# Eight transformer batches on one core: another order of the pipeline, with the residual parked in DRAM

### What does this kernel compute?

```python
x = x + attn_a(layernorm(x))   # 16 heads share one 16-wide query/key; values have 256 channels
x = x + ffn(layernorm(x))      # 256 -> 704 -> 256: silu(gate) * up, then down
x = x + attn_b(layernorm(x))   # latents (64 and 128 wide), 16 heads of 16 + 32 rotary channels, causal
x = x + ffn(layernorm(x))      # the same weights

def ffn(x):
    gate, up = fp4_linear(x, w_gate), fp4_linear(x, w_up)
    return fp4_linear(silu(gate) * up, w_down)
```

### What does the change do?

Group 3 now takes X steps, so only the very first group 0 has M steps. The first attention moves to phase 0, the first feed-forward to phases 1 (six tiles) and 2 (two tiles), the latents to phase 2, project(0) to the head of phase 3. The second feed-forward of the batch before runs in phases 2 (two tiles) and 3 (six); in the last batch, in phases 0, 1 and 2 with two, four and two. Each part does its own moments and normalisation of its tiles. Since XU is done long before XV is needed, it is written to DRAM in phase 3 (`park`) and read into XV in phase 0 (`fetch`); `moved`, the copy from XU to XV, goes away. The output is stored by pairs of tiles.

```diff
-XU_FIRST, XV_FIRST = 3, 8
+FRONT_FF = {1: (0, 1, 2, 3, 4, 5), 2: (6, 7)}
+BACK_FF = {2: (0, 1), 3: (2, 3, 4, 5, 6, 7)}
+LAST_FF = {0: (0, 1), 1: (2, 3, 4, 5), 2: (6, 7)}
...
-    steps = [("M", i) for i in range(n_x if g == 0 else 0)] + [("N", 0)]
+    steps = [("M", i) for i in range(n_x if maxima else 0)] + [("N", 0)]
...
-        while g < 3 and x < n_x and x * (n_e - E_ALONE - E_LAST) < n_x * (i + 1 - E_ALONE):
+        while ahead and x < n_x and x * (n_e - E_ALONE - E_LAST) < n_x * (i + 1 - E_ALONE):
...
         def tasks(n, old, new):
-            if n == 0:
-                return ([OUT_B] if old else []) + [project_group(1)] + \
-                    ([feed_forward(XV, XV_PARTS[0], True)] if old else [])
-            if n == 1:
-                return ([feed_forward(XV, XV_PARTS[1], False)] if old and XV_PARTS[1] else []) + \
-                    [project_group(2)] + ([ATT_A] if new else [])
-            if n == 2:
-                return [project_group(3)] + ([feed_forward(XU, XU_PARTS[0], True)] if new else [])
-            return [feed_forward(XU, XU_PARTS[1], False), LATENTS, project_group(0)] if new else []
+            todo = [OUT_B] if n == 0 and old else []
+            if n < 3 or new:
+                todo.append(project_group((n + 1) % 4))
+            if new:
+                if n == 0:
+                    todo.append(ATT_A)
+                if n in FRONT_FF:
+                    todo.append(feed_forward(XU, FRONT_FF[n]))
+                if n == 2:
+                    todo.append(LATENTS)
+            if old:
+                back = BACK_FF if new else LAST_FF
+                if n in back:
+                    todo.append(feed_forward(XV, back[n], len(FRONT_FF.get(n, ())) if new else 0, False, n == 0))
+            return todo
...
             for n in range(4):
-                run_phase(eng, 4 + n, n, tasks(n, False, True), library)
+                run_phase(eng, 4 + n, (n, n == 0, True), tasks(n, False, True), library)
             with eng.Fori(1, NB - 1):
                 for n in range(4):
-                    run_phase(eng, 8 + n, n, tasks(n, True, True), library)
+                    run_phase(eng, 8 + n, (n, False, True), tasks(n, True, True), library)
             for n in range(4):
-                run_phase(eng, 12 + n, n, tasks(n, True, False), library)
+                run_phase(eng, 12 + n, (n, False, n < 3), tasks(n, True, False), library)
...
+            def store_back(b, tiles, base=0):
+                for j in range(0, len(tiles), 2):
+                    sp.wait_ge(d_added, base + j + 2)
+                    store_y(b, tiles[j:j + 2])
+                sp.wait_ge(stored, 16 * (len(tiles) // 2))
+
+            def park(b):
+                sp.dma_start(residual_d[bass.ds(b, 1), :, :].rearrange("a p n -> p (a n)"),
+                             XU[:, :, :].rearrange("p t c -> p (t c)")).then_inc(parked, 16)
+
+            def fetch(b):
+                sp.dma_start(XV[:, :, :].rearrange("p t c -> p (t c)"),
+                             residual_d[bass.ds(b, 1), :, :].rearrange("a p n -> p (a n)")).then_inc(fetched, 16)
...
             def group_phase(p, n, old, new, b):
                 extras()
-                if n == 1:
+                if n == 0:
                     if old:
-                        if XV_PARTS[1]:
-                            sp.wait_ge(d_added, len(XV_PARTS[1]))
-                        store_y(b - 1)
-                    sp.dma_start(XV[:, :, :], XU[:, :, :]).then_inc(moved, 16)
-                    sp.wait_ge(moved, 16)
+                        fetch(b - 1)
                     if new:
                         load_x(b + 1)
+                if n == 3 and new:
+                    park(b + 1)
                 if n < 3 or new:
                     stack((n + 1) % 4)
+                back = (BACK_FF if new else LAST_FF) if old else {}
+                if n in back:
+                    base = len(FRONT_FF.get(n, ())) if new else 0
+                    store_back(b - 1, back[n], base)
...
                 sp.wait_ge(extras_in, 16 * 5)
                 close(p)
```

More of the change, by code:

```diff
@@ L113, with group_steps @@
 DOWN_LENGTH = 0.1
-XU_FIRST, XV_FIRST = 3, 8
+FRONT_FF = {1: (0, 1, 2, 3, 4, 5), 2: (6, 7)}
+BACK_FF = {2: (0, 1), 3: (2, 3, 4, 5, 6, 7)}
+LAST_FF = {0: (0, 1), 1: (2, 3, 4, 5), 2: (6, 7)}
 WT_START, WT_STEP = 20.0, 1.3
-def group_steps(g):
+def group_steps(maxima, ahead):
     n_e = n_x = G * NCH
-    steps = [("M", i) for i in range(n_x if g == 0 else 0)] + [("N", 0)]
+    steps = [("M", i) for i in range(n_x if maxima else 0)] + [("N", 0)]
     x = 0
@@ L132, in group_steps, with ff_times @@
     return steps, times
[L135 to L148, removed]
+GROUP_STEPS = {(m, x): group_steps(m, x) for m in (False, True) for x in (False, True)}
+def ff_times(tiles, base, alone):
+    ev, n, h0, p0 = [], 2 * len(tiles), 2 * base, base // 2
+    at, pair = {}, [1.7, 2.7]
+    ev += [(0.0, "moments", p0), (1.15, "norm", p0)]
+    t = 4.2
     for k in range(n):
@@ L151, in ff_times @@
         t += 1.0
-        if first and k in (1, 5):
+        if k in (1, 5):
             pair.append(t)
[L154 to L158, removed]
+            t += 1.0 if len(pair) <= len(tiles) // 2 else 0.0
+    for p in range(len(tiles) // 2):
+        ev += [(pair[p], "pair", p0 + p), (pair[p] + 0.2, "pairscale", p0 + p), (pair[p] + 0.9, "pairpool", p0 + p),
+               (pair[p] + 1.4, "xt", p0 + p), (pair[p] + 1.5, "xtcopy", p0 + p)]
     for k in range(n):
-        ev += [(at[k] + GATE_AT, "gate", k), (at[k] + UP_AT, "up", k), (at[k] + TANH_AT, "tanh", k), (at[k], "h", k),
-               (at[k] + 0.65, "hscale", k), (at[k] + 0.85, "hpool", k),
-               (at[k] + HT_AT, "ht", k), (at[k] + HTC_AT, "htcopy", k)]
+        i = h0 + k
+        ev += [(at[k] + GATE_AT, "gate", i), (at[k] + UP_AT, "up", i), (at[k] + TANH_AT, "tanh", i), (at[k], "h", i),
+               (at[k] + 0.65, "hscale", i), (at[k] + 0.85, "hpool", i),
+               (at[k] + HT_AT, "ht", i), (at[k] + HTC_AT, "htcopy", i)]
         if k % 2:
-            ev += [(at[k] + DOWN_AT[alone], "down", k // 2), (at[k] + ADD_AT[alone], "add", k // 2)]
+            ev += [(at[k] + DOWN_AT[alone], "down", i // 2), (at[k] + ADD_AT[alone], "add", i // 2)]
     return sorted(ev), t + 1.7
@@ L325, in build @@
         xn_ready = psem("xn_ready")
+        l_moments = psem("l_moments")
+        lxn_ready = psem("lxn_ready")
+        lxt_psum = psem("lxt_psum")
+        lxt_ready = psem("lxt_ready")
         xt_psum = psem("xt_psum")
@@ L352, in build @@
         o_added = psem("o_added")
+        a_added = psem("a_added")
         xmax_ready = psem("xmax_ready")
@@ L461, in down_bank, with maxima_done, feed_forward @@
             return PS[:, 2, :] if alone else B7
[L463 to L473, removed]
+        def maxima_done(maxima, kind, i):
+            return i + 1 + (G * NCH if kind == "X" and maxima else 0)
+        OUT_B, LATENTS, ATT_A = ("out_b", (True,), 10.5), ("latents", (), 24.0), ("att_a", (), 54.0)
         def project_group(g, beside=True):
             return ("project", (g, beside), 14.5)
-        def feed_forward(xb, tiles, first, alone=False):
-            return ("ff", (xb, tiles, first, alone), ff_times(tiles, first, alone)[1])
+        def feed_forward(xb, tiles, base=0, alone=False, summed=False):
+            return ("ff", (xb, tiles, base, alone, summed), ff_times(tiles, base, alone)[1])
         def tasks(n, old, new):
-            if n == 0:
-                return ([OUT_B] if old else []) + [project_group(1)] + \
-                    ([feed_forward(XV, XV_PARTS[0], True)] if old else [])
-            if n == 1:
-                return ([feed_forward(XV, XV_PARTS[1], False)] if old and XV_PARTS[1] else []) + \
-                    [project_group(2)] + ([ATT_A] if new else [])
-            if n == 2:
-                return [project_group(3)] + ([feed_forward(XU, XU_PARTS[0], True)] if new else [])
-            return [feed_forward(XU, XU_PARTS[1], False), LATENTS, project_group(0)] if new else []
+            todo = [OUT_B] if n == 0 and old else []
[13 more added lines that the diff above has]
+            return todo
         def run_phase(eng, p, group, todo, library):
@@ L499, in run_phase @@
             stretch = 1.0
-            if isinstance(group, int) and todo:
-                stretch = T_TIMES[group][-1] / sum(STRETCH[task] * length for task, _, length in todo)
-                stretch = min(stretch * (LAST_STRETCH if group == 3 else 1.0), MOST_STRETCH)
+            if isinstance(group, tuple) and todo:
+                times = GROUP_STEPS[group[1:]][1]
+                stretch = min(times[-1] / sum(STRETCH[task] * length for task, _, length in todo), MOST_STRETCH)
             side, t0, before = [], 0.0, None
@@ L509, in run_phase @@
             main = []
-            if isinstance(group, int) and "attend" in library:
```

(127 more changed lines are left out.)

39 lines of the change are left out of this document (24 added, 15 removed).

### Where does the old version spend its time?

The page is one execution under the profiler, slowest core; times in us unless marked ns, Lnnn a source line. Parts: engine busy times, 40 slices in busy tenths (PEclk is TensorE's granted clock), DMA queues, the critical chain, the costliest instruction groups (busy, mean ns, idle before and its releaser), DMA issues.

```text
span 4385.7 us, 59116 instructions
## 1 busy us (share of the span) xinstructions
PE 3312.0 (76%) x21180; PEld 1748.2 (40%) x21180; DVE 2759.3 (63%) x6518; ACT 1540.9 (35%) x3108; POOL 1747.1 (40%) x2542
## 2 busy tenths in 40 slices
PE   5558876788768877688776887678886788778876
PEld 3323443343434444344343443344343443434324
DVE  6844584856749566584656747486583856749437
ACT  2214333333324433233333333333333333324342
POOL 2621262633526244261533515354261633526216
PEclk8779898899979998799888999889997898979887
DMA  2022101121020210202102111112101121020210
GB/s 61 1 60 65 37 4 37 34 65 37 3 64 7 65 37 3 70 1 65 37 3 71 39 39 28 37 34 65 37 3 37 34 65 37 3 70 1 71 24 10
DMA packets 96908, 160.62 MB, mean 37 GB/s; under 512 B 13904, under 2 KB 33232, under 8 KB 95568
## 3 DMA queue, kind: packets, MB, share of 16 engines
q1 hardware_dynamic: 94704, 155.76, 14.1%
q10 hardware_dynamic: 1888, 0.84, 0.1%
HBM read 81.05 MB, written 58.72 MB: 32 GB/s over the span
## 4 chain that ended last, share of the span: by engine, by line
PE 33%; DVE 27%; POOL 15%; issue 11%; ACT 7%; DMA 5%; SPq 1%; POOLq 0%; ACTq 0%; DVEq 0%; another core or an unknown queue 0%
DVE NM L1474 8%; POOL HQ L756 4%; PE PS L1003 3%; PE PS L814 3%; DMA BIG<-content_parts_d 3%; PE PS L1076 3%; PE PS L1138 3%; PE PS L849 3%; PE PS L944 2%; PE PS L850 2%; POOL SC L750 2%; ACT XN L1226 2%; DVE ST L1380 2%; PE PS L1135 2%; PE PS L832 2%
## 5 line engine op out<-in xcount | busy, mean ns | idle before, releaser
L1214 ACT ACTIVATE BIG<-PS 128x512 f32<-128x512 f32 (+3 forms) x1536 | 701.7, 489 | 1006.6 <-PE PS L850 1002.5
L1474 DVE TENSOR_REDUCE NM<-PS 128x1 f32<-128x512 f32 (+3 forms) x1536 | 798.8, 546 | 126.4 <-PE PS L835 93.2
L832 PE MATMUL PS<-BIG 128*128 128x512 f16 (+3 forms) x1536 | 486.2, 351 | 314.6 <-DVE NM L1474 226.8
L849 PE MATMUL PS<-BIG 128*128 128x512 f16 (+3 forms) x1536 | 519.6, 346 | 121.6 <-ACT BIG L1214 51.3
L680 POOL TENSOR_SCALAR_AFFINE_SELECT BIG<-BIG 128x512 f32<-128x512 f32 x256 | 181.8, 710 | 905.3 <-ACT BIG L1214 904.9
L1003 PE MATMUL PS<-WGU_hi,SC 128*128 128x352 f16 x2048 | 489.0, 330 | 60.6 <-DVE SC L1581 43.5
L850 PE MATMUL PS<-QX,KX 128*128 128x512 f16 (+3 forms) x1536 | 515.7, 343 | 0.0
L706 POOL TENSOR_TENSOR SC<-SC 128x512 f32<-128x512 f32 x128 | 162.1, 1266 | 770.3 <-DVE SC L1642 770.3
L832 PEld LDWEIGHTS PS<-BIG 128*128 128x128 f16 x1536 | 150.1, 99 | 577.8 <-DVE NM L1474 427.8
L750 POOL TENSOR_TENSOR SC<-SC 128x352 f16<-128x352 f32 x256 | 238.6, 932 | 336.8 <-DVE SC L1418 326.5
L814 PE MATMUL PS<-BIG,VB 128*32 128x512 f32 (+3 forms) x3072 | 354.9, 537 | 20.9 <-POOL BIG L680 20.8
(11 more groups left out here) (213 smaller groups left out, 6009.0 us busy)
## 6 DMA issues: line engine op xcount, KB each, us to landing
BIG<-rope_parts_d SPq DMA_DIRECT2D x192, 256.0 KB, 4.0
rope_parts_d<-SC SPq DMA_DIRECT2D x128, 256.0 KB, 2.4
BIG<-content_parts_d SPq DMA_DIRECT2D x128, 128.0 KB, 5.6
XU<-n_L_attn_a_hidden_states SPq DMA_DIRECT2D x8, 1024.0 KB, 6.4
content_parts_d<-SC SPq DMA_DIRECT2D x64, 128.0 KB, 2.6
XV<-XU SPq DMA_DIRECT2D x8, 1024.0 KB, 5.6
out_y<-XV SPq DMA_DIRECT2D x8, 1024.0 KB, 4.5
content_parts_d<-CLQ SPq DMA_DIRECT2D x32, 128.0 KB, 2.6
```

The source lines that it names most:

```text
L832: last = mm(o[:, 0:w], q[:, s, qt * P:(qt + 1) * P], kk[:, s, k0:k1], start=True, stop=not diagonal)
L849: mm(o[:, 0:q1 - q0], kk[:, s, kt * P:(kt + 1) * P], q[:, s, q0:q1], start=True, stop=False)
L1214: ac.activation(PT[:, n % 2, s, 0:q1 - q0], ring(u, kind)[:, 0:q1 - q0], ACT.Exp, scale=SCALE_B).then_inc(e_done, 1)
L1474: ve.tensor_reduce(out, o[:, 0:k1 - k0], AX.X, ALU.max, negate=True).then_inc(m_done, 1)
```

### How fast was the old version?

| what | value |
|---|---|
| time, median of 3 (lowest to highest) | 4372.32 us (4372.05 to 4387.54) |
| profiled execution: its own time, and its span | 4387.45 us, 4385.7 us |
| busy share of PE, DVE, POOL, ACT | 76%, 63%, 40%, 35% |
| granted TensorE clock, mean | 0.878 of full speed |
| phases 0 to 3 of the first batch start at | 298.9, 392.6, 505.8, 615.6 us; the loop at 743.4 |
| phases 0 to 3 of the last batch start at | 3900.0, 4075.0, 4144.5, 4214.8 us; end 4385.7 |
| second half of a projection spilled, after the start of phase 2 of the loop | 24.9 us (1559.6 to 1584.5) |
| copy of 1024 KB from XU to XV, issue to landing | 5.6 us |

### What was predicted before the run?

It took each phase to be bound by its longest chain, with no engine full. Six loops saving 78 us, the first batch losing 16 and the last saving 40 gave 4372 - 102 = 4270 us, range 4165 to 4385.

### What happened to the run time?

New time over old: 1.030, so slower.

The changed kernel takes 4508.45 us (median of 4 runs, 4502.38 to 4514.41) against 4374.76 us before, a ratio of 1.030 with a 95% interval of 1.0274 to 1.0325: 3% slower. The span of its profile is 4505.3 us against 4385.7.

The account below looks back on a forecast made before the run.

Parts of the forecast that it names:

- the sum of a pass: One pass of the loop's four new phases was forecast at about 513 us, 13 less than 525.9.
- two stretches: Two stretches on the path, 21 us at group 3's spill and 15 us behind the maxima, were to be removed.
- Each phase lasts as long as its longest chain: In the loop, barriers close four phases of 111.6, 108.8, 128.9 and 176.6 us; chains set them, no engine is full.
- nothing else could fill PE, 21 us: From group 3's spill to the next phase PE had no other work, 21 us, which the change removes.
- The 15 us with PE busy for 6.3: Behind the maxima opening the next phase stand 15 us with PE busy for 6.3, which the change removes.
- A start and a tail: Each feed-forward part pays some 20 us of start and tail plus 13.6 a tile: six tiles 102, two 47.
- Latents: The latents, moved to phase 2, were to take about 25 us there.
- Phase 0 takes 120 us: Phase 0 of a pass was to take the old 111.6 and some 9 us for output projection, so 120.
- Phase 2 takes 144 us, phases 1 and 3 take 122 to 127: In a pass, phase 2 was summed as 25+47+25+47, about 144 us or some less; phases 1 and 3 at 122 to 127.
- The first batch loses 16 us, the last gains 40: The first batch loses about 16 us to maxima beside its first attention; the last saves about 40 in almost bare phases.
- The strongest other way: Short feed-forwards repay start, normalisation and tail; phase 2 grows to 165, six-tile phases to 135; about 4490 us; slower had 0.15.

### Why was the prediction wrong?

The kernel became 3% slower, 4508.45 us against 4374.76, mainly because the change cuts two feed-forwards into four separate parts, and a part begins and ends with a serial chain through all engines that other work fills only in part. With the second feed-forward put back into one piece, and nothing else, the kernel took 4419.07 us, 89 less, about two thirds of what was lost; with the first, 4435.52. Those two edits give the same price: two tiles as a part of their own made phase 2 longer by 42 to 44 us, and by 28 to 29 us the phase where they only prolonged a running part. A fifth part cost its phase 45.4 us. The price holds for this interleaving: with the same four parts and only the made-up times of the interleaving changed, the kernel took 4595.39 us.

The step that failed is the sum of a pass, 513 us where 545.0 were measured. It was added up from the new phases alone, with terms too low: phase 2 at 144 us took 161, the latents in it 37 us for 25; phase 0 at 120 us took 126, with the wait for the fetch of XV put at nothing. It looked sound because two stretches, 36 us together, were taken for idle time to be won, which they were only in small part. The forecast was 102 us less and the span of the profile grew by 120; of these 222 us the loop holds 192, and the last batch, which saved 5.5 us where 40 were said, 34.

Point by point:

- *Each phase lasts as long as its longest chain, and no engine is full.* Borne out, and not carried through. In one pass of the kernel before, the last side task of each phase ended 104.0, 102.0, 116.8 and 176.0 us after the phase's start, 498.8 in all of 525.9 us; in the changed kernel 124.7, 126.9, 155.4 and 127.9, which is 534.9 of 542.6 us. Of these 36 us the feed-forwards have 34: from first moments to last sum they lasted 271 us before and 305 after.
- *From the spill at the end of group 3's phase nothing else could fill PE, 21 us, and the change removes them.* Misread: PE was busy for 11.7 of these 21.3 us (first row below), with the second half of the projection and the attention's last steps. From the last side task to the end of group 3's phase it was 12.1 us before and 3.2 after; over all four phases 27.1 and 7.7.
- *The 15 us with PE busy for 6.3 stand behind the maxima and are a loss that the new order removes.* Misread too: the maxima go on to 1861 us, 16 us past this stretch, and DVE was busy for 12.8 of the 15 us, 5.4 of them with maxima, the rest with the projection's last steps and, from 1836.99 on, with the statistics and moments of the second feed-forward (last rows below). That start is not removed by moving the maxima, and each further part has one. With the maxima put back to the head of phase 0 the new order took 4508.64 us, the same.
- *A start and a tail cost some 20 us together, a tile 13.6, so six tiles 102 and two 47.* About right: the six-tile parts lasted 104.4 us each, the two-tile parts 41.4 and 54.6. So the forecast did pay for the parts. By its own prices two more parts cost 40 us a pass and the two stretches bring 36: nothing was left to gain, and the sum, which was not set against the old phases term by term, said 13.
- *Latents take about 25 us.* They took 37 us (63.2 to 100.5 us into phase 2), and 36 in the kernel before.
- *Phase 0 takes 120 us: the old 111.6 and some 9 for the output projection.* It took 126. The first addition of the output projection waits for the fetch of XV, DVE for 7.05 us and PE behind it for 5.22 in one pass.
- *Phase 2 takes 144 us, phases 1 and 3 take 122 to 127.* Phase 2 came to 161, phases 1 and 3 to 127 and 131.
- *The first batch loses 16 us, the last gains 40.* The first lost 13. The last gained 5.5: with three parts of two, four and two tiles its first three phases took 116.4, 108.4 and 88.0 us, before 174.9, 69.6 and 70.3. No run changed these parts.
- *The strongest other way: short feed-forwards pay start, normalisation and tail again, phase 2 grows to 165, about 4490 us.* This is nearest to what happened, at 0.15; but it gave the phases with six tiles 135 us, and they took 127 and 131.

The rows of the kernel before for the second and third point, as windows and as DVE's timeline:

```profile
1776.06:1797.33 21.27, 11.72 (x78) 4.91 (x78) 5.06 (x10) 6.46 (x17) 7.28 (x8) 0.83 0.72 173
```

```profile
1836.99 0.73 DVE L1380 BATCH_NORM_STATS2 ST<-XV 128x6 f32<-128x256 f32 x2
...
1861.18 0.48 DVE L1478 TENSOR_TENSOR NM<-NM 128x16 f32<-128x16 f32 x1
```

The window has its length, then PE, PEld (weight loads), DVE, ACT and POOL busy, the granted clock, the DMA share and GB/s; L1478 is the step behind the last maximum.

The Trainium skill, in "Perfetto Trace Analysis", section Optimization Strategy, says that where the most-contended engine changes over time, interleaving such regimes may improve performance. Here the maxima, which use PE and DVE, were interleaved with a feed-forward; the run that undid this differs by 0.2 us in 4508, so in this order nothing was gained by it.

Open: with both feed-forwards whole the kernel took 4432.1 us, still 1.2% slower than before. Of this, 14 us lie in the first batch and some 5 us in each pass; there phase 2 ends with its attention at 90.6 us while phases 1 and 3 take 156 and 160, and PE stands for 3.2 to 6.2 us at the head of phase 0 behind the fetch. That wait is as long as the 5 us, but no run removed it. Nor did one go into the lengths that the interleaving assumes, or put back the factor of 0.8 by which the kernel before shortened those of group 3.

### What carries over to other kernels?

Before dealing out a chain of dependent steps over several stages, measure from one trace how long it takes from its first instruction to its first steady step, and from its last steady step to its result; each further piece pays both. Set the new sum against the old one term by term, with each term read from the trace of the kernel before. A stretch in which one engine idles is a loss to be removed only if no other engine is working towards what comes next: read the busy time of all engines in it. Even busy times by stage are no aim where a chain, not an engine, sets the stage's end. A value that is ready long before it is needed is not there in time if its transfer is only issued at the head of the stage that reads it first.

### What was not expected of the hardware?

Where the chain left TensorE idle, its clock was lower too. In phase 2 of the changed kernel the granted clock was 0.82 of full speed in the mean, between its two levels of 1.2 and 2.4 GHz (0.5 and 1), where phases 1 and 3 had 0.92 and 0.90 at nearly the same busy time of PE (105 against 102 and 103 us). Windows from the end of its first part into the latents, with the length, then PE, PEld, DVE, ACT and POOL busy and the clock:

```profile
1601.50:1611.50 10.00, 7.56 (x68) 4.04 (x60) 6.41 (x17) 5.15 (x9) 7.47 (x13) 1.00 0.01 2
1611.50:1621.50 10.00, 5.26 (x30) 2.60 (x30) 7.57 (x35) 0.67 (x3) 0.00 (x0) 0.78 0.00 1
1621.50:1631.50 10.00, 5.29 (x39) 3.90 (x40) 2.75 (x5) 5.53 (x11) 0.00 (x0) 0.50 0.00 0
```

PE was busy for about half of the 10 us in which the clock left its upper level, and it stood at the lower one, 0.50, for the next 10 us. How much of the length of phase 2 is owed to the clock, no run shows.
